# Zero products in the scan passes, the first norm inside the first pass, longer runs of zeros ahead of stages

### What is the reference?

```python
x = x + L1_attn(layernorm(x), ...)       # the Mamba block, cut down:
for i in range(4):
    residual = hs + residual if residual is not None else hs
    hs = layer_norm(residual, norm_w[i], norm_b[i])
    x, z = split(hs @ in_w.T)
    x = silu(causal_conv4(x) + cb)
    x_dbl = x @ xp_w.T                   # rank 64 for dt, 16 columns B, 16 columns C
    dt = softplus(x_dbl[..., :64] @ dtp_w.T + dtp_b)
    # for each token: h = exp(dt * A) * h + (dt * x) * B;  y = sum over 16 states of h * C
    y = (scan(dt, A, B, C, x) + Dp * x) * silu(z)
    hs = y @ out_w.T
return layer_norm(hs + residual, fnorm_w, fnorm_b)
```

### Which lines change?

Four things change. While it waits for the join, TensorE multiplies zeros 18 times (256 columns) into a half bank that the projection will start afresh; for that the waits for `bc_out` and `added` come ahead of them. Ahead of the gate products it adds 12 products of zeros (512 columns) to the bank of sums. The first norm loses its block: its statistics open the first pass, tiles 0 and 1 of the residual are written first, tiles 2 and 3 after the first front's statistics, ScalarE's table is loaded once, and 48 zeros of 256 columns replace 8 of 512 and 16 of 256. `FILL` goes from 8 to 12, the last norm of the block gets a run of 14, and the alignment's run goes from 8 to 14; the run of the feed-forward stays at 12.

```diff
+    def apply(self, v, tiles):
+        mean, rstd = self.mean, self.rstd
+        for t in tiles:
+            v.tensor_scalar(self.dst[:, t, :], self.src[:, t, :], mean[:, t:t + 1], rstd[:, t:t + 1],
+                            ALU.subtract, ALU.mult).then_inc(self.ready, 1)
+
     def normalise(self, v):
-        ...
+        self.deviation(v)
+        self.apply(v, range(self.tiles))
-FILL = 8
+FILL = 12
+GATE_ZEROS, PROJECT_ZEROS = 12, 18
 def mamba(chip):
-        with ExitStack() as ctx:
-            first = LayerNorm(chip, ctx, "m_first", chip.x, m.res)
-            ...
-                @block.vector
-                def _(v):
-                    first.vector(v)
-                @block.tensor
-                def _(pe):
-                    fill(pe, chip)
-                @block.scalar
-                def _(a):
-                    first.scalar(a)
-        MambaPasses(chip, m, stage).run()
+        first = LayerNorm(chip, stage, "m_first", chip.x, m.res)
+        MambaPasses(chip, m, stage, first).run()
 # MambaPasses.run, TensorE
-                for _ in range(2 * FILL):
+                for _ in range(4 * FILL):
                     pe.matmul(self.half(NARROW, 0), nothing[:, 0:P], nothing[:, 0:CH], start=True, stop=True)
+                pe.wait_ge(self.zero, 1)
...
+                        if front is not None and core is not None and what == "gate":
+                            self.add_zeros(pe)
 # ScalarE
-                a.preload_act_table_set(EXP_AND_LN)
+                self.first.scalar(a)
 # VectorE
+                self.first.statistics(v)
+                self.first.deviation(v)
+                self.first.apply(v, range(CT))
+                v.wait_ge(self.first.ready, CT)
...
+                        if front == 0 and what == "stats":
+                            self.first.apply(v, range(CT, NT))
+                        if front == 1 and what == "input" and n == 0:
+                            v.wait_ge(self.first.ready, NT)
 # GpSimd and SyncE: the clearing of used semaphores moves here
+                g.memset(self.m.h_t[:, 0:PAD], 0.0).then_inc(self.zero, 1)
+                self.chip.sweep(g, 0, 2)
...
+                self.chip.sweep(sp, 1, 2)
+    def add_zeros(self, pe):
+        nothing = self.chip.early.nothing
+        for _ in range(GATE_ZEROS):
+            pe.matmul(self.chip.bank[:, SUM, :], nothing[:, 0:P], nothing[:], start=False, stop=False)
 def project(self, pe, k):
+        pe.wait_ge(self.f["bc_out"], min(k + 2, PASSES))
+        if k >= 1:
+            pe.wait_ge(s["added"], k)
+        for _ in range(PROJECT_ZEROS):
+            pe.matmul(self.half(NARROW, 1), nothing[:, 0:P], nothing[:, 0:CH], start=True, stop=True)
         pe.wait_ge(s["gated"], k + 1)
-        pe.wait_ge(self.f["bc_out"], min(k + 2, PASSES))
 # mamba_out: new
+            @block.tensor
+            def _(pe):
+                fill(pe, chip, FILL + 2)
 # alignment
-                fill(pe, chip)
+                fill(pe, chip, FILL + 2)
 # feed-forward
-                fill(pe, chip, 12)
+                fill(pe, chip)
```

More of the change, by code:

```diff
@@ L130, in statistics, with normalise @@
         v.tensor_tensor(var[:], var[:], tmp[:], ALU.add).then_inc(self.var_ready, 1)
-    def normalise(self, v):
+    def apply(self, v, tiles):
         mean, rstd = self.mean, self.rstd
-        self.deviation(v)
-        for t in range(self.tiles):
+        for t in tiles:
             v.tensor_scalar(self.dst[:, t, :], self.src[:, t, :], mean[:, t:t + 1], rstd[:, t:t + 1],
                             ALU.subtract, ALU.mult).then_inc(self.ready, 1)
+    def normalise(self, v):
+        self.deviation(v)
+        self.apply(v, range(self.tiles))
     def deviation(self, v):
@@ L1385, in mamba, with __init__ @@
         m = MambaTiles(chip, stage)
-        with ExitStack() as ctx:
-            first = LayerNorm(chip, ctx, "m_first", chip.x, m.res)
[L1388 to L1398, removed]
-                @block.vector
-                def _(v):
-                    first.vector(v)
-                @block.tensor
-                def _(pe):
-                    fill(pe, chip)
-                @block.scalar
-                def _(a):
-                    first.scalar(a)
-        MambaPasses(chip, m, stage).run()
+        first = LayerNorm(chip, stage, "m_first", chip.x, m.res)
+        MambaPasses(chip, m, stage, first).run()
         mamba_out(chip, m)
 class MambaPasses:
-    def __init__(self, chip, m, ctx):
-        self.chip, self.m = chip, m
+    def __init__(self, chip, m, ctx, first):
+        self.chip, self.m, self.first, self.zero = chip, m, first, chip.sem("m_zero")
         names = ("stats", "moments", "log", "rough", "newton", "shift", "normed", "turned", "h", "conv", "gate", "x_silu",
```

### What does the profiler show before the change?

How to read it: one execution, slowest core, us unless ns; L and a number is a source line. 1 busy time by engine, 2 the same in 40 slices (tenths; PEclk the granted TensorE clock), 3 DMA queues, 4 the chain that set the end, 5 groups by cost and what they waited for, 6 DMA issues and landing times. The chain is left out here.

```text
span 619.2 us, 6972 instructions; the slowest of 8 cores (613.1 to 619.2 us)
## 1 busy us (share of the span) xinstructions
PE 391.6 (63%) x1617; PEld 242.2 (39%) x1617; DVE 475.1 (77%) x1249; ACT 309.6 (50%) x701; POOL 282.8 (46%) x173
## 2 busy tenths in 40 slices
PE   3299899787896159577776968677777640000343
PEld 1178688365454034443444444444434320000121
DVE  4479798478572497889889797888789678999665
ACT  1378686243223758586866868576785240000012
POOL 6503600250150178696977779597869422000000
PEclk9679899799798679888988989788897975555557
DMA  4594000000000524317080623408052000000000
GB/s 107 146 292 138 3 2 3 1 0 2 0 1 1 155 120 129 144 22 254 2 272 1 162 112 96 178 6 268 1 189 86 1 2 9 8 6 9 1 1 8
DMA packets 24588, 45.42 MB, mean 73 GB/s; under 512 B 8042, under 2 KB 14307, under 8 KB 24419
## 3 DMA queue, kind: packets, MB, share of 16 engines
q1 hardware_dynamic: 22723, 43.84, 22.7%
q10 hardware_dynamic: 1824, 1.14, 0.9%
HBM read 42.49 MB, written 0.39 MB: 69 GB/s over the span
## 5 line engine op out<-in xcount | busy, mean ns | idle before, releaser
L1653 POOL TENSOR_TENSOR m_read<-m_state,m_c_rep 128x1024 f32<-128x1024 f32 x62 | 144.7, 2353 | 19.8 <-DVE m_state L1623 6.2
L1542 PE MATMUL bank<-m_read,ident 128*128 128x512 f32 x256 | 125.4, 641 | 22.9 <-POOL m_read L1653 22.9
L1574 ACT ACTIVATE bank<-bank,w_a 128x256 f32<-128x256 f32 (+1 forms) x256 | 101.7, 454 | 24.2 <-DVE m_state L1623 16.1
L1596 POOL TENSOR_TENSOR m_inp<-m_u_kept,m_b_rep 128x1024 f32<-128x1024 f32 x32 | 75.1, 2348 | 63.0 <-DMA m_b_rep<-m_rows 28.8
L1623 DVE TENSOR_TENSOR_SCAN m_state<-bank,m_state,m_inp 128x256 f32<-128x256 f32 x128 | 84.8, 729 | 9.9 <-ACT bank L1574 9.0
L1614 DVE TENSOR_TENSOR_SCAN m_state<-bank,m_inp 128x512 f32<-128x512 f32 x64 | 74.3, 1206 | 16.9 <-ACT bank L1574 16.6
L1542 PEld LDWEIGHTS bank<-m_read,ident 128*128 128x128 f32 x256 | 52.0, 210 | 82.8 <-issue 53.5
L554 ACT ACTIVATE s_prob<-bank,s_shift 128x512 f32<-128x512 f32 x64 | 43.9, 688 | 14.3 <-DVE s_shift L478 14.2
L471 DVE TENSOR_REDUCE s_top<-bank 128x1 f32<-128x512 f32 x64 | 43.8, 685 | 6.7 <-PE bank L421 6.0
L2374 PE MATMUL bank<-db_follow,db_below 77*77 77x256 f16 x4 | 1.7, 427 | 69.0 <-DVE db_follow L2285 69.0
L452 PE MATMUL bank<-s_probt,s_vpad 128*128 128x128 f32 x320 | 43.3, 285 | 0.0
(11 more groups left out here) (442 smaller groups left out, 804.0 us busy)
## 6 DMA issues: line engine op xcount, KB each, us to landing
m_b_rep<-m_rows SPq DMA_DIRECT2D x32, 512.0 KB, 7.5
m_c_rep<-m_rows SPq DMA_DIRECT2D x32, 512.0 KB, 9.6
w_taps<-in_mb_conv SPq DMA_DIRECT2D x1, 2048.0 KB
w_in_w<-in_mb_in SPq DMA_DIRECT2D x1, 1024.0 KB
s_k<-kparts SPq DMA_DIRECT2D x6, 128.0 KB, 2.5
w_out_w<-in_mb_out SPq DMA_DIRECT2D x1, 512.0 KB
s_q<-qparts SPq DMA_DIRECT2D x3, 128.0 KB, 2.4
s_q<-qparts ACTq DMA_DIRECT2D x3, 128.0 KB, 3.7
```

Of the source, the lines that this page charges most:

```text
L1542: done = pe.matmul(self.chip.bank[:, SUM, :], self.chip.ident[:], m.read[:, q % READS, n % PAIR].rearrange("p c t -> p (c t)"), start=(n = ...
L1574: last = a.activation(self.half(DECAY + at % DECAYS, c)[:, first:], step_of(m, k)[:, c, first:], ACT.Exp, scale=m.w.a[:, k // CHUNKS, c, n ...
L1596: return eng.tensor_tensor(lanes(m.inp[:, q % INPUTS]), u.unsqueeze(1).broadcast_to([P, PAIR, NCH, CH]), over_channels(m.b_rep, p), ALU.mult)
L1653: return eng.tensor_tensor(m.read[:, q % READS], lanes(m.state[:, p]), over_channels(m.c_rep, p), ALU.mult)
```

### What were the times without the change?

| | before |
|---|---|
| time, median of 3 (us) | 622.52 (620.98 to 622.70) |
| profiled execution, its own time (us) | 621.01 |
| span of the slowest core, of all cores (us) | 619.2, 613.1 to 619.2 |
| mean granted TensorE clock | 0.827 to 0.835 |
| busy: PE, DVE, ACT, POOL | 63%, 77%, 50%, 46% |
| first norm ahead of the passes, passes, rest of the block (us from the start) | 184.6 to 188.6, 188.9 to 494.1, 494.4 to 499.1 |

### What was predicted before the run?

The prediction took VectorE to bound the passes, waiting at two places for a chain through TensorE. Its terms, -4 - 1.2 - 1.5 - 1 + 1.3, gave -6.4 us and 616.0 us, range 609.5 to 621.0.

### Did it help?

The kernel now needs 1.3% less time.

| | before | changed |
|---|---|---|
| time, median of 4 (us) | 622.61 | 614.74 |
| ratio to before, with its 95% interval | | 0.9871 (0.9844 to 0.9898) |
| time of the profiled execution (us) | 621.01 | 612.43 |
| span of the slowest core, of all cores (us) | 619.2, 613.1 to 619.2 | 610.6, 602.1 to 610.6 |
| mean span of the eight cores (us) | 616.5 | 605.7 |

The kernel became 1.3% faster, 8.0 us by the ratio. The first lines are from the page of the changed kernel, whose slowest core is core 5: busy time and share, then tenths of busy time and of the granted clock in 40 slices.

The account below looks back on a forecast made before the run.

Parts of the forecast that it names:

- The passes, predicted -4 us: Scan passes: with the clock kept up, waits for residual and gate shrink; 4 us counted after GpSimd takes back some.
- the discount: Passes: of 4 us from the residual's wait and 2.5 from the gate's, GpSimd takes back some, leaving 4 us.
- The norm moved into the first pass, predicted -1.2 and -1.5 us: First norm: one table load, two tiles fewer, no block change save 1.2 us; longer zeros save 1.5 in the first convolution.
- The longer runs of zeros ahead of stages, predicted -1 us: Attention and experts: longer runs may keep the clock up for their first products, 1 us together.
- The zeros ahead of the last projection, predicted +1.3 us: Last projection: it waited only 0.79 us, so 2.1 us of zeros delay it by about 1.3 us.
- The way to the other side: Seven passes: clock falls anyway, half-speed zeros push projection and gate back 1 us each, giving 627 us; chance of slower 0.09.

### Why the time fell, and where the prediction was right and wrong

**The main cause.** TensorE waited in every scan pass, ahead of the projection for VectorE's join (the scans' sum times the gate) and ahead of the gate products for ScalarE's silu, and in many passes its granted clock had fallen from 1.0 to 0.5 (2.4 to 1.2 GHz) when the work came. Over eight cores and seven passes the clock, averaged over a product group, was below 0.95 in 45 of the 56 projections and 33 of the 56 gate products before, and in 7 and 0 in the changed kernel. Both products lie on a chain that VectorE, the bound of the passes, waits for, and zeros multiplied in those waits keep the clock at 1.0.

With both kinds of zeros taken out and all else kept, the clock was low in 50 projections and 37 gate products and the kernel took 0.9955 of the time before; with them it took 0.9871: 5.2 of the 8.0 us (3.7, when the changed kernel was measured again on another chip, at 0.9896). With the zeros ahead of the projection alone it took 0.9860 (low in 1 and 23), with those ahead of the gate alone 0.9907 (51 and 0), so most of it lies at the projection. One result does not fit in: with the projection's zeros alone and the runs ahead of the stages short again, the kernel took 0.9951 on that other chip, where four of its cores show a clock of 0.81 for a part of the profiled execution, so how the rest divides stays open. The Trainium skill, page "TensorE: Matmul & The Clock Gate", section "HAM oscillation — how this bites in real kernels", describes a loop whose waits let the clock fall, so that each next group of products starts slow. These traces agree: in one stage the gate products took 2.08 us at 0.50 behind 3.74 us of waiting, and 1.13 us at 1.00 with zeros in the wait.

**The passes, predicted -4 us: the mechanism right, the size wrong.** The step that failed was the discount. The prediction took 4 us from the residual's wait and 2.5 from the gate's, and then said that GpSimd, nearly as busy, would take some back. No such loss shows. In the mean over the eight cores VectorE's wait for the residual fell from 4.8 to 0.8 us, and ScalarE's wait for the gate from 11.3 to 8.5. VectorE's waits for the decays (the factors of the scans, which ScalarE issues behind the gate) fell from 25.7 to 23.1. VectorE's two gains add to 6.6 us, and the seven passes fell by 6.4, from 246.8 to 240.3; beside the kernel without zeros it is 7.7 us of waits and 7.9 of passes. GpSimd's waits pointed there beforehand: on the core read for the prediction its inputs waited 20.4 us for VectorE's scans, so it partly follows VectorE.

**The norm moved into the first pass, predicted -1.2 and -1.5 us: right.** From the norm to the first scan input (the product dt*x) it is 24.0 us in place of 26.5 in the mean over the cores. On one core the first logarithm came 4.3 us after the norm's start in place of 5.55, since ScalarE loads its table once, two tiles are written in place of four and a block change is gone. The convolution took 3.72 us in place of 5.41 behind the run of 48 zeros, at the upper clock level. Without zeros in the passes this term and the longer runs are what is left, and that kernel was 2.8 us faster than before by its ratio. No run took the pieces of this term apart.

**The longer runs of zeros ahead of stages, predicted -1 us: no effect on the time shown.** The experts' part fell by 1.9 us in the mean over the cores, since their first products ran at the upper level (on one core 8 products in 1.06 us in place of 1.89; on seven of eight cores about 1.06, on one before), and it returned when the runs were made short again. The time did not: 0.9859 of before with short runs, 0.9871 with long ones, with intervals that overlap. Nor did the cross attention gain: 40.4 us in place of 40.3. The query product was slow on two cores before (2.08 us) and on none after (1.13), but the second group of scores was slow on three cores (4.29 us) where it had been on one (the others 2.59); with the runs short again it was two and two. Whether the long run moved the fall there is not shown.

**The zeros ahead of the last projection, predicted +1.3 us: right in kind, smaller in size.** The join is done before the 18 zeros are, and the projection starts 1.07 us later than the join's end, where it had started 0.06 us later. The stretch from the last scan input to the final norm grew by 0.7 us in the mean: by 0.9 on the six cores that had taken 35.7 us, while core 0, whose last sums had run at the lower level, fell from 37.4 to 36.6.

**The sum.** The prediction's -6.4 us and 616.0 us stand against -7.9 and 614.74. In the mean over the cores the parts are -6.4 (passes), -2.5 (first norm), -1.9 (experts), +0.7 (last pass) and -0.7 elsewhere, -10.8 in all. The slowest core, which makes the time, gained 8.6 in the profiled execution, because it lay 2.7 us above the mean before and 4.9 after. That the total came near is in part luck: the passes and the experts were put 3.3 us too low, the prediction did not reckon with a spread among the cores, and the wider spread took 2.2 us away again. The way to the other side, zeros at half speed that push the work back, did not come about: in the stage looked at, both runs of zeros were done more than a microsecond ahead of the work.

### What carries over to other kernels?

Where a bound engine waits for a short product behind a long wait of TensorE, read the granted clock of that product's window: at 0.5, zeros in the wait can give back up to half of the product's time (here 1.13 us in place of 2.08), if they end before the work arrives. Price what is won by the idle time of the engine that bounds the stage, and discount it for another busy engine only where that engine's own waits do not already follow the first. With eight cores whose clock falls at different places, the mean core and the slowest core are two results, and only the second is the time.

### What did the runs show of the hardware that was not expected?

Cores that run the same program differ by where their clock falls. In one execution of the changed kernel the two cores whose first two groups of scores ran at the upper level (about 2.6 us each) took 38.9 us for the cross attention, the three with the first group slow (4.1 to 4.2 us) 39.9 to 40.1, and the three with both slow 41.7. The experts took 29.3 to 32.6 us and the first scan pass 34.1 to 37.1; what makes the slowest core's first pass longest is not shown.

A wait without zeros stays in the first scan pass. Its first sums ran at half speed on all eight cores, 3.67 to 3.78 us for four products that take 1.88 us later in the pass, behind 14 to 17 us of waiting for GpSimd. Whether zeros there would shorten the kernel was not tried.
